# A two-layer transformer block on one core: 128-row contractions, regrouped experts, a reordered first stage and a feed forward one sequence ahead

## The chip, the cores and the metric

The kernel runs on one core of one Trainium2 chip. It is one program for two transformer layers, with all activations kept in on-chip memory (SBUF) between them. The metric is the device time of one launch in microseconds (us), lower is better. Runs of the kernel before took 1084.72, 1108.79 and 1103.42 us; the median is 1103.42.

## What is computed

There are B = 8 sequences of N = 512 tokens with D = 128 channels. Each layer is `x += ga * attention(norm(x)); x += gb * ffn(norm(x))`, where norm is a layer norm scaled and shifted per sequence by vectors made from `c` (the modulation), and ga, gb are gates made from `c` too.

- Layer 0 attention: linear attention, 16 heads, causal, rotary positions.
- Layer 0 ffn: a mixture of 8 dynamic experts (width 64) and a shared one (width 256). Routing in short:

```python
full_logits = x @ gate_w.T                      # T x 9, T = 4096 tokens
# up to four experts by repeated arg-max of the 8 dynamic logits; rw: their normalised weights
mask_dyn = (rw > 0) * (cumsum(rw > 0, axis=0) <= cap)      # capacity: a prefix sum over all tokens
gw = softmax(where(expert_mask == 0, -inf, full_logits))
global_w = concat([rw * sum(gw[:, :8]), gw[:, 8:]]) * expert_mask
y_dyn = (silu(x @ Wg_e.T) * (x @ Wu_e.T)) @ Wd_e.T         # for each expert e
out = sum_e global_w[e] * y_dyn[e] + global_w[8] * y_shared
```

- Layer 1 attention: latent attention, 8 heads, softmax over 512 keys per head.
- Layer 1 ffn: weights replaced by `alpha * sign(w)`, width 512, `out = gelu(h @ bw1.T + b1) @ bw2.T + b2`.

## The kernel before

The program is a row of blocks. Between two blocks all engines meet at a barrier; inside one, each engine has its own instruction list, and semaphores are the only order between engines. Waits are written by hand (`wait_ge`, `then_inc`), so the order on each engine is the order of the code. A 512-token sequence is four tiles of 128 tokens. Values that need more precision than one fp32r pass are split in a high and a low part (`hi`, `lo`), so a projection is two or three matmuls of 128x512 into one bank (`product3`, L1122 to 1126: hi·hi, hi·lo, lo·hi).

1. `prepare` (from L102): loads, the modulation vectors (`ps_col`, L159) and the gate rows (`ps_row`, L165; stored to memory by SP and loaded back, spread over all partitions). POOL fills the zeroed head buffers of both parities (L144, L145). DVE ends with a cast of the `spread` table, a constant of 1 MB that places head channels (L191).
2. `linear_attention` (L207 on): a pipelined loop, one sequence ahead.
3. `routing` (L798): for each sequence stats (DVE), rstd (POOL), xn (DVE), a turn of four transposes (PE, L779), the modulation `hT` and its high part `moe_h_hi` (ACT), the low part (POOL) and the 9 logits (PE, L854).
4. `route` (L891): DVE computes the routing over all 4096 tokens at once in about 40 dependent steps, with a wait for its own semaphore after each (`then`); PE transposes the expert weights meanwhile; ACT has two Exps (L962, L969). The prefix sum over tiles is done on DVE by doubling (L1031, L1032).
5. `expert_layers` (L1068 on): the experts are packed in six units of 128 hidden channels, four dynamic (two experts each) and two shared. For each sequence and unit: gate and up (six matmuls), silu on ACT, product and weighting on DVE, and `down`. The routing weight of each hidden channel comes from a matmul of 64 rows, `e_ps_w <- e_stacked, e_pick` (L1149).
6. `fold_latent`: folds the latent projections.
7. `latent_attention` (L1399 on): `rounds` calls a body with a front sequence and a back one: eight rounds, the first with a front only, then seven of both, then a last one with a back only. Per head h and tile t, PE issues `rough_scores` of the front (L1530: rows 0 to 63 of `q_hi` and `key_hi`, into `a_ps_m`), of which DVE takes each query's largest (`a_top`, L1750), and for the back `scores` (L1539 and L1540, 128 rows), of which ACT takes the exponentials (L1668). POOL sums the exponentials (L1481). `a_ps_m` and `a_ps_s` have two banks each: a rough matmul waits for `a_top` of two steps before. At the end of a round DVE turns the maxima into `a_shift` (L1766, factor −1.0), which SP stores into row 64 of `q_hi`, where the precise scores use it as a shift. Between heads, PE also has the queries of the front (L1514, L1520) and `quad_values` of the back (L1550).
8. `binarise` (L1798): loads the binary weights, takes signs and mean sizes, turns them.
9. `feed_forward` (L1865): a pipelined loop. PE (L1909 to 1923): eight `up` matmuls of a sequence (L1914, L1915), then for each of four quarters q `down` (L1919), with the next sequence's turn (L779) after q = 0. The next sequence's chain is then hT, hi (ACT, L784, L1932), lo (DVE, L1950), up.

## Time and profile before

| what | value |
|---|---|
| runs | 1084.72, 1108.79, 1103.42 us |
| median | 1103.42 us |
| the profiled execution's own time | 1088.85 us |
| its span in the profile | 1087.0 us |
| instructions | 15645 |
| PE, DVE, ACT, POOL busy | 84%, 59%, 41%, 38% of the span |

The profile is one execution. Where the stages lie in it, in us from the start: prepare 0 to 19.3, linear attention to 266.5, routing norms to 307.4, route to 344.4, experts to 494.9 (their first 8.6 us are loads), fold to 505.8, latent attention to 1000.1 (its first round 523.7 to 558.4, the seven full rounds 558.4 to 947.1, the last 947.1 to 1000.1), binarise to 1010.5, feed forward to 1087.0. Busy time is the time in which an engine worked on an instruction; matmuls overlap in PE's pipeline, so what one costs is the distance from its start to the next start. PEclk is the granted clock of TensorE, 1.00 being full.

### The profile page before, as it was taken

Reading aid. Unit: us, or ns where it says so; the run is one execution under the profiler, and the core shown is the slowest. Engines: PE = TensorE matmul, PEld = TensorE weight load, DVE = VectorE, ACT = ScalarE, POOL = GpSimd, SP = SyncE. Lnnn points to the kernel's source line nnn. Section 1 sums busy time; section 2 is a strip of 40 time slices with the busy share of each in tenths; the row PEclk is TensorE's granted clock in tenths of the full one; section 3 lists DMA queues with packets and bytes.
Section 4 is the critical chain, followed back from the end, with each engine's and each line's share of the span. In section 5 each row is a group of like instructions: output and inputs, shape, how many; then the busy total and the mean of one; then the engine's idle time right before and its main releaser. Section 6 shows DMA issues by size and latency. Waiting matters only on the chain. (4 is left out here: it accounts for less than half of the span.)

```text
span 1087.0 us, 15645 instructions
## 1 busy us (share of the span) xinstructions
PE 909.5 (84%) x4858; PEld 531.4 (49%) x4858; DVE 637.2 (59%) x1439; ACT 445.8 (41%) x772; POOL 414.5 (38%) x429
## 2 busy tenths in 40 slices
PE   3688899984632999995999999999999999985676
PEld 2355556563521677774344444444444444333565
DVE  3366666764565454553555767767767676624464
ACT  1434444441320322220235555646464646452544
POOL 6233333321510001011007474747474645573243
PEclk9799999997555999996559999999999999998699
DMA  6311111111001000000000000000000000000011
GB/s 211 87 40 41 40 39 39 40 40 30 14 3 43 8 1 0 0 0 1 0 1 1 2 1 2 1 1 0 1 0 1 1 2 1 2 1 23 0 39 39
DMA packets 24528, 21.53 MB, mean 20 GB/s; under 512 B 6274, under 2 KB 19313, under 8 KB 24218
## 3 DMA queue, kind: packets, MB, share of 16 engines
q1 hardware_dynamic: 24090, 20.73, 7.1%
q8 instruction: 28, 0.46, 0.2%
q0 software_dynamic: 384, 0.13, 0.1%
q14 instruction: 26, 0.21, 0.1%
HBM read 10.22 MB, written 2.11 MB: 11 GB/s over the span
## 5 line engine op out<-in xcount | busy, mean ns | idle before, releaser
L1750 DVE TENSOR_REDUCE a_top<-a_ps_m 128x1 f32<-128x512 f32 x256 | 175.8, 690 | 116.5 <-PE a_ps_m L1530 116.5
L1668 ACT ACTIVATE a_expo<-a_ps_s 128x512 f32<-128x512 f32 x256 | 151.8, 598 | 115.2 <-PE a_ps_s L1540 111.8
L1481 POOL TENSOR_TENSOR a_expo_sum<-a_expo_sum,a_expo 128x512 f32<-128x512 f32 x112 | 143.7, 1283 | 19.2 <-ACT a_expo L1668 8.6
L1530 PE MATMUL a_ps_m<-a_key_hi,a_q_hi 64*128 64x512 f32 x256 | 132.6, 526 | 4.8 <-DVE a_top L1750 2.4
L1539 PE MATMUL a_ps_s<-a_q_both,a_key_hi 128*128 128x512 f32 x256 | 122.5, 478 | 2.1 <-ACT a_expo L1668 2.1
L1481 POOL TENSOR_TENSOR a_expo_sum<-a_expo 128x512 f32<-128x512 f32 x56 | 71.6, 1278 | 120.3 <-ACT a_expo L1668 119.7
L646 DVE TENSOR_TENSOR masked<-ps_e,causal 128x512 f32<-128x512 f32 x128 | 86.1, 683 | 51.6 <-PE ps_e L400 51.3
L1540 PE MATMUL a_ps_s<-a_q_hi,a_key_lo 128*128 128x512 f32 x256 | 101.8, 398 | 0.0
L1530 PEld LDWEIGHTS a_ps_m<-a_key_hi,a_q_hi 64*128 64x128 f32 x256 | 49.8, 197 | 101.5 <-issue 67.7
L1539 PEld LDWEIGHTS a_ps_s<-a_q_both,a_key_hi 128*128 128x128 f32 x256 | 48.4, 189 | 76.7 <-issue 45.0
L400 PE MATMUL ps_e<-q_heads,k_stack 128*128 128x512 f32 x128 | 62.8, 551 | 23.2 <-DMA q_heads<-q_stack 21.6
L1719 DVE RECIPROCAL a_inverse<-a_total 128x64 f32<-128x64 f32 x128 | 66.9, 535 | 23.8 <-ACT a_total L1657 23.8
L1550 PE MATMUL a_ps_v<-a_expo,a_value 128*32 128x512 f32 x512 | 64.8, 602 | 2.5 <-ACT a_expo L1668 2.5
L1192 ACT ACTIVATE e_silu_g<-e_ps_g 128x512 f32<-128x512 f32 x48 | 28.6, 597 | 92.4 <-PE e_ps_g L1126 92.4
L1113 POOL TENSOR_TENSOR x<-e_scaled,x 128x512 f32 (+1 forms) x8 | 10.3, 1285 | 134.0 <-DVE e_scaled L1225 134.0
L1219 DVE TENSOR_TENSOR e_hidden<-e_product,e_ps_w 128x512 f32<-128x512 f32 x48 | 32.9, 686 | 45.7 <-PE e_ps_w L1149 41.8
L1649 ACT ACTIVATE a_q_both<-a_ps_f 128x512 fp32r<-128x512 f32 x64 | 38.2, 598 | 39.7 <-PE a_ps_f L1520 39.7
L1156 PE MATMUL e_ps_y<-moe_down,e_hidden 128*128 128x128 f32 x384 | 53.4, 283 | 0.2 <-DVE e_hidden L1219 0.2
L1156 PEld LDWEIGHTS e_ps_y<-moe_down,e_hidden 128*128 128x128 f32 x384 | 47.8, 192 | 7.8 <-issue 6.2
L1540 PEld LDWEIGHTS a_ps_s<-a_q_hi,a_key_lo 128*128 128x128 f32 x256 | 48.9, 191 | 2.4
L400 PEld LDWEIGHTS ps_e<-q_heads,k_stack 128*128 128x128 f32 x128 | 25.0, 205 | 48.1 <-issue 17.0
L772 DVE TENSOR_SCALAR n_xn<-x,n_moments,n_rstd 128x128 f32 (+1 forms) x96 | 29.6, 371 | 29.2 <-POOL n_rstd L757 29.1
(318 smaller groups left out, 1682.0 us busy)
## 6 DMA issues: line engine op xcount, KB each, us to landing
q_heads<-q_stack SPq DMA_DIRECT2D x128, 64.0 KB, 2.0
x<-in_L_attn_x_dram SPq DMA_DIRECT2D x8, 256.0 KB, 2.8
gates<-gate_scratch SPq DMA_DIRECT2D x1, 2048.0 KB, 7.3
out_dram<-x SPq DMA_DIRECT2D x8, 256.0 KB, 2.3
spread_raw<-in_spread_dram SPq DMA_DIRECT2D x1, 1024.0 KB, 7.4
wmod<-in_L_wmod_dram SPq DMA_DIRECT2D x2, 384.0 KB, 3.6
f_wo<-in_L_attn_W_O_dram SPq DMA_DIRECT2D x1, 512.0 KB
z_w<-in_L_ffn_w_dram SPq DMA_DIRECT2D x2, 256.0 KB
```

The costliest lines, as they stand in the source:

```text
L400: eng.matmul(ps_e[n % 2][:, :], k_stack[:, p, g, c * P:(c + 1) * P], q_heads[:, p, g, :, c * P:(c + 1) * P], start=True, stop=True).then_i ...
L646: eng.tensor_tensor(masked[:, n % MASKED, :].rearrange("p (j n) -> p j n", j=J0), ps_e[n % 2][:, :].rearrange("p (j n) -> p j n", j=J0), c ...
L1156: last = eng.matmul(ps_y[:, t * P:(t + 1) * P], hidden[:, u % 2, t * P:(t + 1) * P], r.down[:, u, :], start=(u == 0 and t == 0), stop=(u = ...
L1481: eng.tensor_tensor(expo_sum[:, h % RING, :], expo[:, h % RING, 0, :] if t == 1 else expo_sum[:, h % RING, :], expo[:, h % RING, t, :], AL ...
L1530: eng.matmul(ps_m[n % 2][:, :], q_hi[0:DKV, p, h, t * P:(t + 1) * P], key_hi[0:DKV, p, :], start=True, stop=True).then_inc(rough, 1)
L1539: eng.matmul(ps_s[n % 2][:, :], key_hi[:, p, t * P:(t + 1) * P], q_both[:, p, h, :], start=True, stop=False)
L1540: eng.matmul(ps_s[n % 2][:, :], key_lo[:, p, t * P:(t + 1) * P], q_hi[:, p, h, :], start=False, stop=True).then_inc(scores_done, 1)
L1550: last = eng.matmul(ps_v[DC * j:DC * (j + 1), :], value[:, p, t, :], expo[:, (4 * quad + j) % RING, t, :], start=(t == 0), stop=(t == T - ...
L1649: eng.activation(q_both[:, p, h, :], ps_f[n % 2][:, :], ACT.Copy).then_inc(emptied[n % 2], 1)
L1668: eng.activation(expo[:, h % RING, t, :], ps_s[n % 2][:, :], ACT.Exp, scale=SCALE).then_inc(expo_done, 1)
L1719: eng.reciprocal(inverse[:, at], total[:, quad, at]).then_inc(inverse_done, 1)
L1750: eng.tensor_reduce(top[:, n:n + 1], ps_m[n % 2][:, :], AX.X, ALU.max).then_inc(top_done, 1)
```

## The change

- Prepare: `spread` is built by eight ACT copies of the identity into a buffer that POOL zeroes; POOL zeroes one parity of the head buffers here and the other in linear attention, after the rstd of sequence 1 (SP's placement of sequence 1 waits for it). Gate rows come before module columns. Semaphores of finished blocks are cleared by `sweep` on POOL in the middle of later stages.
- Experts: three blocks in place of three, cut otherwise. `shared_expert`: norms and logits with the shared expert's gate, up and down of the same sequence beside them. `route`: the routing chain on DVE, with the 32 dynamic gate and up units (4 × 8) on PE beside it; even units' products on POOL, odd ones on DVE between steps of the chain. The prefix sum over tiles is a matmul with a table, `earlier`. `weigh_experts`: the weighting and the down projections, with 128 rows in the weight matmul (`pick` and `stacked` are padded).
- Latent attention: `rough_scores` contracts 128 rows. The upper 64 rows of the operands repeat what the lower have, so the score doubles and the shift's factor is −0.5. `quad_values(0)` of two tiles come together at t = 2. SP loads the binary weights.
- Binarise is part of the feed forward's block. PE goes down(s, q), up(s + 1, q), and the turn of s + 2 after q = 0.

```diff
@@ prepare
-                eng.wait_ge(spread_in, 16)
-                eng.tensor_copy(w.spread[:, :, :, :], spread_raw[:, :, :, :])
...
+                for part, quadrants in enumerate(((0, 2), (1, 3), (0, 1), (2, 3))):
+                    for quadrant in quadrants:
+                        eng.activation(w.spread[:, part, :, :].rearrange("p g (j q d) -> p g j q d", q=4, d=HD0)[:, :, :, quadrant, :],
+                                       k.ident[:, :].rearrange("p (g j d) -> p g j d", g=G0, d=HD0), ACT.Copy)
@@ linear_attention, gpsimd
                 norm_rstd(1)
+                w.zero_heads(eng, 1).then_inc(heads_zero, 1)
+                eng.wait_ge(heads_zero, 1)
+                k.sweep(eng)
@@ shared_expert, tensor (new)
+                for s in range(B):
                     eng.wait_ge(h_done, s + 1)
+                    if s + 1 < B:
+                        norm.tensor_turn(eng, ps_t, s + 1, 1 - s % 2)
+                    eng.wait_ge(h_kept, s + 1)
+                    eng.wait_ge(low_done, s + 1)
+                    gate_up(s, DYN_UNITS)
+                    if s > 0:
+                        down(s - 1, UNITS - 1)
+                    logits(s)
+                    gate_up(s, UNITS - 1)
+                    down(s, DYN_UNITS)
+                    if s < 3:
+                        turn_dyn(s)
@@ route, gpsimd and tensor (new)
+                for n in range(0, B * DYN_UNITS, 2):
+                    s, u = divmod(n, DYN_UNITS)
+                    if n == SPARE * DYN_UNITS:
+                        eng.wait_ge(mask_done, 1)
...
+                    eng.tensor_tensor(r.product(s, u), silu_g[:, n % 4, :], up_kept[:, n // 2 % 2, :], ALU.mult).then_inc(product_done[0], 1)
...
+                for n in range(B * DYN_UNITS):
...
+                    if n == COUNTING:
...
+                        eng.wait_ge(mask_done, 1)
...
+                    if n >= 2:
+                        eng.wait_ge(silu_done, n - 1)
+                    product3(eng, r, ps_g[n % 2], r.gate_hi[:, u, :], r.gate_lo[:, u, :], s).then_inc(gate_done, 1)
+                    if n >= 2 and n % 2 == 0:
+                        eng.wait_ge(up_copied, n // 2)
+                    elif n >= 2:
+                        eng.wait_ge(product_done[1], n // 2)
+                    product3(eng, r, ps_u[n % 2], r.up_hi[:, u, :], r.up_lo[:, u, :], s).then_inc(up_done, 1)
@@ weigh_experts, tensor (new)
+                for s in range(B):
+                    if s + 1 < B:
+                        turn_weights(s + 1)
+                    for u in range(DYN_UNITS):
                         down(s, u)
+                        if s + 1 < B and u > 0:
+                            weigh(s + 1, u - 1)
@@ latent_attention
-                    eng.matmul(ps_m[n % 2][:, :], q_hi[0:DKV, p, h, t * P:(t + 1) * P], key_hi[0:DKV, p, :],
+                    eng.matmul(ps_m[n % 2][:, :], q_hi[:, p, h, t * P:(t + 1) * P], key_hi[:, p, :],
...
-                            if back is not None and h in (4, 5) and t % 2 == 0:
-                                quad_values(back, 1 - p, 0, (h % 2) * 2 + t // 2)
+                            if back is not None and h in (4, 5) and t == 2:
+                                quad_values(back, 1 - p, 0, (h % 2) * 2)
+                                quad_values(back, 1 - p, 0, (h % 2) * 2 + 1)
...
-                        eng.tensor_scalar(shift[:, :], ps_f[TOP % 2][0:HT, 0:P], -1.0, None, ALU.mult).then_inc(emptied[TOP % 2], 1)
+                        eng.tensor_scalar(shift[:, :], ps_f[TOP % 2][0:HT, 0:P], -0.5, None, ALU.mult).then_inc(emptied[TOP % 2], 1)
@@ feed_forward, tensor
-                    for q in range(Q1):
-                        eng.matmul(ps_up[q][:, :], w.sign1T[:, q, :], h_hi[:, p, :], start=True, stop=False)
-                        eng.matmul(ps_up[q][:, :], w.sign1T[:, q, :], h_lo[:, p, :], start=False, stop=True).then_inc(up_done, 1)
-                    for q in range(Q1):
-                        eng.wait_ge(gelu_done, s * Q1 + q + 1)
...
+                for s in range(B):
+                    for q in range(Q1):
+                        down(s, q)
+                        if s + 1 < B:
+                            up(s + 1, q)
+                        if q == 0 and s + 2 < B:
+                            turn(s + 2)
```

PE in the expert stage, two units of the order before: `e_ps_g` and `e_ps_u` are the banks of gate and up, `e_ps_w` that of the weights, `e_ps_y` the result.

```order
L1149 MATMUL e_ps_w<-e_stacked,e_pick 128x512
L1124 MATMUL e_ps_g<-moe_h_hi,moe_gate_hi 128x512
L1125 MATMUL e_ps_g<-moe_h_lo,moe_gate_hi 128x512
L1126 MATMUL e_ps_g<-moe_h_hi,moe_gate_lo 128x512
L1124 MATMUL e_ps_u<-moe_h_hi,moe_up_hi 128x512
L1125 MATMUL e_ps_u<-moe_h_lo,moe_up_hi 128x512
L1126 MATMUL e_ps_u<-moe_h_hi,moe_up_lo 128x512
L1149 MATMUL e_ps_w<-e_stacked,e_pick 128x512
L1156 MATMUL e_ps_y<-moe_down,e_hidden 128x128 x4
```

PE in the route stage of the change, around the counting of tokens, where the gate and up matmuls of units 21 and 22 stand.

```order
L1108 MATMUL r_ps_sums<-r_ones,r_mask 128x128 x2
L1110 MATMUL r_ps_in<-r_mask,r_causal 128x256
L817 MATMUL r_ps_dyn_g<-moe_h_hi,moe_gate_hi 128x512
L818 MATMUL r_ps_dyn_g<-moe_h_lo,moe_gate_hi 128x512
L819 MATMUL r_ps_dyn_g<-moe_h_hi,moe_gate_lo 128x512
L817 MATMUL r_ps_dyn_u<-moe_h_hi,moe_up_hi 128x512
L818 MATMUL r_ps_dyn_u<-moe_h_lo,moe_up_hi 128x512
L819 MATMUL r_ps_dyn_u<-moe_h_hi,moe_up_lo 128x512
L1114 MATMUL r_ps_in<-r_earlier,r_tile_sums 128x256 x2
```

Gate and up have moved from the stage behind the routing into it, and the downs and weights have stayed behind. The same place on DVE, where `L1163` is a product of an odd unit between the steps of the routing chain:

```order
L1202 TENSOR_TENSOR moe_product<-r_index_f,r_experts 128x1024
L1163 TENSOR_TENSOR moe_product<-r_silu_dyn,r_ps_dyn_u 128x512
L1205 TENSOR_TENSOR moe_product<-moe_product,r_slot_w 128x1024
L1163 TENSOR_TENSOR moe_product<-r_silu_dyn,r_ps_dyn_u 128x512
L1207 TENSOR_REDUCE r_rw<-moe_product 128x256
L1208 TENSOR_SCALAR r_mask<-r_rw 128x256
L1210 COPY r_tile_sums<-r_ps_sums 128x256
```

The products stand in the chain's own queue, two of them in the last four steps before the mask. PE in the feed forward before, and after:

```order
L1914 MATMUL d_ps_up<-d_h_hi,b_sign1T 128x512
L1915 MATMUL d_ps_up<-d_h_lo,b_sign1T 128x512
L1919 MATMUL d_ps_y<-b_sign2T,d_hidden 128x128 x4
L779 MATMUL d_ps_h<-ident,n_xn 128x128 x4
L1919 MATMUL d_ps_y<-b_sign2T,d_hidden 128x128 x12
```

```order
L2053 MATMUL d_ps_y<-b_sign2T,d_hidden 128x128 x4
L2045 MATMUL d_ps_up<-d_h_hi,b_sign1T 128x512
L2046 MATMUL d_ps_up<-d_h_lo,b_sign1T 128x512
L794 MATMUL d_ps_h<-ident,n_xn 128x128 x4
L2053 MATMUL d_ps_y<-b_sign2T,d_hidden 128x128 x4
L2045 MATMUL d_ps_up<-d_h_hi,b_sign1T 128x512
L2046 MATMUL d_ps_up<-d_h_lo,b_sign1T 128x512
```

Before, the four pairs of ups stand together ahead of their own sequence's downs, and the turn is that of the next sequence. After, each quarter's down is followed by the same quarter's up of the next sequence, and the turn is that of the sequence after it.

## Rows read from the trace of the kernel before

**Rows 1.** The page, busy time of each engine: us, share of the span, instructions.

```profile
PE 909.5 (84%) x4858; PEld 531.4 (49%) x4858; DVE 637.2 (59%) x1439; ACT 445.8 (41%) x772; POOL 414.5 (38%) x429
```

**Rows 2.** Stretches: from:to, us, busy us of each engine (instructions), PEclk, DMA share, GB/s.

```profile
0.00:19.30 19.30, 5.71 (x26) 4.70 (x26) 7.64 (x9) 1.47 (x2) 17.43 (x7) 1.00 0.66 211
...
266.50:307.40 40.90, 21.58 (x97) 20.39 (x97) 18.73 (x97) 11.43 (x17) 20.15 (x25) 0.50 0.11 30
307.40:344.40 37.00, 6.59 (x22) 4.60 (x22) 31.44 (x152) 5.28 (x9) 0.72 (x3) 0.50 0.01 2
...
353.00:494.90 141.90, 137.59 (x734) 104.41 (x733) 72.58 (x112) 34.58 (x57) 12.13 (x20) 0.99 0.01 2
...
523.70:558.40 34.70, 31.41 (x53) 13.57 (x54) 23.25 (x44) 8.86 (x16) 1.26 (x2) 0.50 0.00 0
558.40:947.10 388.70, 382.83 (x1541) 167.81 (x1544) 259.01 (x464) 220.09 (x383) 216.13 (x184) 0.99 0.00 1
947.10:1000.10 53.00, 39.36 (x209) 18.15 (x208) 22.14 (x37) 21.07 (x38) 34.09 (x28) 0.94 0.00 1
...
1026.20:1067.10 40.90, 32.05 (x226) 28.46 (x224) 26.89 (x77) 20.95 (x30) 19.49 (x25) 1.00 0.11 32
```

**Rows 3.** Timeline of DVE at the end of prepare: start, duration in us, instruction, idle before.

```profile
14.39 4.66 DVE L191 CAST spread<-spread_raw 128x2048 fp32r<-128x2048 f32 x1
```

**Rows 4.** Timeline of PE in the expert stage.

```profile
406.25 1.05 PE L1156 MATMUL e_ps_y<-moe_down,e_hidden 128*128 128x128 f32 x8
407.06 0.48 PE L1124 MATMUL e_ps_g<-moe_h_hi,moe_gate_hi 128*128 x1
...
407.84 0.39 PE L1124 MATMUL e_ps_u<-moe_h_hi,moe_up_hi 128*128 x1
...
408.53 1.05 PE L1156 MATMUL e_ps_y<-moe_down,e_hidden 128*128 128x128 f32 x8
```

**Rows 5.** Timeline of the route stage, the Exp table on ACT and the mask on DVE.

```profile
307.45 1.28 ACT L962 ACT_TABLE_LOAD   x1 [2.03 <-PEq L813]
...
332.60 0.29 DVE L1023 TENSOR_SCALAR r_mask<-r_rw 128x256 f32<-128x256 f32 x1
```

**Rows 6.** Timeline of PE in a full round of latent attention.

```profile
639.89 0.49 PE L1530 MATMUL a_ps_m<-a_key_hi,a_q_hi 64*128 64x512 f32 x1
640.31 0.51 PE L1539 MATMUL a_ps_s<-a_q_both,a_key_hi 128*128 128x512 f32 x1
640.65 0.40 PE L1540 MATMUL a_ps_s<-a_q_hi,a_key_lo 128*128 128x512 f32 x1
640.98 0.49 PE L1530 MATMUL a_ps_m<-a_key_hi,a_q_hi 64*128 64x512 f32 x1
```

**Rows 7.** Timeline of PE in the first round, clock 0.50.

```profile
523.71 0.79 PE L1530 MATMUL a_ps_m<-a_key_hi,a_q_hi 64*128 64x512 f32 x1 [0.69 <-ACT a_q_hi L1644]
524.43 0.79 PE L1520 MATMUL a_ps_f<-a_q_hi,l_minus_upper 128*128 128x512 f32 x1
...
525.58 1.22 PE L1530 MATMUL a_ps_m<-a_key_hi,a_q_hi 64*128 64x512 f32 x2
```

**Rows 8.** Stretches of one full round: heads 0 to 3, head 4, the whole round.

```profile
622.14:641.40 19.26, 19.26 (x57) 9.19 (x56) 14.13 (x24) 13.62 (x24) 14.28 (x12) 1.00 0.01 1
641.40:649.40 8.00, 8.00 (x40) 2.70 (x39) 5.21 (x14) 3.48 (x7) 6.19 (x6) 1.00 0.00 0
...
sum 55.80, PE 54.83 PEld 24.10 DVE 38.65 ACT 31.51 POOL 31.37; mean PE 9.14 PEld 4.02 DVE 6.44 ACT 5.25 POOL 5.23
```

**Rows 9.** Timeline of the feed forward: DVE low part, first up, low part later, downs.

```profile
1017.33 0.69 DVE L1950 TENSOR_TENSOR d_h_lo<-d_hT,d_h_hi 128x512 fp32r<-128x512 f32 x1 [2.68 <-ACT d_h_hi L1932]
1018.17 0.77 PE L1914 MATMUL d_ps_up<-d_h_hi,b_sign1T 128*128 128x512 f32 x1 [2.35 <-DVE d_h_lo L1950]
...
1049.01 1.80 DVE L1950 TENSOR_TENSOR d_h_lo<-d_hT,d_h_hi 128x512 fp32r<-128x512 f32 x1 [0.93 <-ACT d_h_hi L1932]
...
1055.37 2.84 PE L1919 MATMUL d_ps_y<-b_sign2T,d_hidden 128*128 128x128 f32 x24
```

More of the change, by code:

```diff
@@ L156, in _ @@
                 for l in range(2):
+                    for n, chunk in enumerate((2, 5)):
+                        at = (2 * l + n) * D
+                        last = eng.matmul(ps_row[0:B, at:at + D], silu_cT[:, l, :],
+                                          wmod[:, l, chunk * D:(chunk + 1) * D], start=True, stop=True)
+                last.then_inc(rows_done, 1)
+                for l in range(2):
                     for n, chunk in enumerate((0, 1, 3, 4)):
@@ new lines, in down @@
+                def down(s, u):
+                    eng.wait_ge(product_done, s * 2 + u - DYN_UNITS + 1)
+                    if u == DYN_UNITS and s > 0:
+                        eng.wait_ge(y_kept, s)
+                    for t in range(T):
+                        last = eng.matmul(ps_y[:, t * P:(t + 1) * P], product[:, u % 2, t * P:(t + 1) * P], r.down[:, u, :],
+                                          start=(u == DYN_UNITS and t == 0), stop=(u == UNITS - 1), skip_group_check=True)
+                    last.then_inc(down_done, 1)
@@ L860, in _ @@
+                down(B - 1, UNITS - 1)
             @block.scalar
@@ L1174, in _ @@
[L1174 to L1178 removed]
+                        last = eng.matmul(ps_y[s % 2][:, t * P:(t + 1) * P], r.product(s, u)[:, t * P:(t + 1) * P], r.down[:, u, :],
+                                          start=(u == 0 and t == 0), stop=(u == DYN_UNITS - 1), skip_group_check=True)
+                    if u == DYN_UNITS - 1:
+                        last.then_inc(down_done, 1)
@@ L1865, in feed_forward @@
-def feed_forward(nc, a, k, w, out):
-    with ExitStack() as stack:
-        m = Memory(nc, stack)
-        norm = Norm(m, k, 1, SB, CB)
         hT = m.sb("d_hT", [P, 2, N])
@@ L1882, in _ @@
             def _(eng):
-                with eng.Fori(0, B) as s:
+                for s in range(B):
                     eng.wait_ge(x_done, s + 1)
@@ new lines, in down @@
+                def down(s, q):
+                    eng.wait_ge(gelu_done, s * Q1 + q + 1)
+                    if q == 0 and s >= 2:
+                        eng.wait_ge(scaled_done, s - 1)
+                    for t in range(T):
+                        last = eng.matmul(ps_y[s % 2][:, t * P:(t + 1) * P], hidden[:, s % 2, q, t * P:(t + 1) * P], sign2T[:, q, :],
+                                          start=(q == 0 and t == 0), stop=(q == Q1 - 1), skip_group_check=True)
+                    if q == Q1 - 1:
+                        last.then_inc(y_done, 1)
```

1011 lines of the change are left out of this document (570 added, 441 removed).

## The prediction

> **What bounds the kernel now.** I read the page's head first [rows 1]: TensorE (PE) is busy for 84% of the span of 1087.0 us. A share over stages that differ says little, so the second view is the table of stretches [rows 2]. There the reader should see three kinds. In the expert stage (353 to 494.9) and in the seven full rounds of latent attention (558.4 to 947.1) PE is busy for 137.59 of 141.9 and 382.83 of 388.7 us at a clock of 0.99: what PE costs there is the time. In the norm and routing stages (266.5 to 344.4) PE is busy for 28 of 78 us, at 0.50 (1.2 of 2.4 GHz): a serial chain of norms, then one of VectorE (DVE busy 31.44 of 37.0). In the feed forward (1026.2 to 1067.1, five sequences) PE is busy for 32.05 of 40.9: a serial chain again. A timeline inside a stage then gives the price of one step.
>
> **The change, part by part.** All sums are made against the profiled execution, 1088.85 us (span and 1.85 around it); the median of the runs shown, 1103.42, lies 1.3% above it, so a time like the median would add some 12 us to what I forecast.
>
> *Prepare.* It ends now with the cast of the spread table, 14.39 to 19.05 [rows 3], after the gate rows. The cast and its 1 MB transfer go; eight short copies of ScalarE (ACT) run beside the other work. POOL's zeroing halves: its busy 17.43 [rows 2] becomes about half, 8.6, plus 1.7 for the smaller table (an estimate by size). The end is then the gate rows' chain and the module columns, at about 13.3: −5.5 (bounds −4 and −6.5). The other half of the zeroing, 8.6 us, falls into the first sequence of linear attention, where POOL idles once it has handed over the first sequence's operands; I cost it at nothing, and if that cover were short the placement of sequence 1 would be up to 8.6 late. The clears of semaphores that move off the start of the norm stage are in the next term.
>
> *Norm, routing, experts.* Now 40.9 + 37.0 + 8.6 + 141.9 = 228.4 us [rows 2]. After: three stages in which PE's matmuls lie beside the chains. Prices at full clock [rows 4]: three 128x512 matmuls of one form take 0.69 (0.23 each), a down projection 0.81 to its follower, six matmuls and the down 2.28.
> - Shared expert (starts and ends of stages here are estimates from the length of the old starts): start 9.7 (weights, first norm); per sequence a turn 0.67, 12 × 0.232 = 2.78, two downs 2.1 and the logits 1.0, so 6.55, × 8 = 52.4; three dynamic transposes 3.2; some 3 for the stretch before the clock rises. About 68.
> - Route: 32 units of six matmuls, 32 × 1.39 = 44.6. The routing chain must bring the mask before unit 21. Its mask stands 25.2 us after the stage begins (332.60 − 307.4) [rows 5]; ten multiplies of 0.69 put between its steps and the four split operations taken out of it make about 32, when PE has done 29 us: a stall of 3.5. Two changes between Exp and Silu cost two table loads each way, 1.28 each [rows 5], of which I count 3; counting matmuls 2. About 55.
> - Weigh: start 5; per sequence four downs, four picks and a turn, 5.8; end 2.2. About 52, and 2 for the barriers.
> Sum 177: **−51**. Bounds: −7 if PE stays at 1.2 GHz through the first two stages (44 us dearer), −67 if starts and stalls vanish.
>
> The Trainium skill bears on the route stage. In the feed forward DVE's d_h_lo takes 1.80 us beside a POOL add and 0.69 alone [rows 9]. The page "SBUF — State Buffer" (terms: shared port pair) says that DVE with two SBUF inputs and GpSimd exclude each other for whole instructions. By that rule the chain's steps with two SBUF inputs would wait for the 16 products that POOL now makes; it is the fourth rival.
>
> *Latent attention.* A step is three matmuls. In the steady state it takes 0.42 + 0.34 + 0.33 = 1.09 us [rows 6], where three of one form take 0.69 [rows 4]: 0.39 too much, right around the rough scores, which alone have 64 contraction rows. At half clock the same is seen in the open: rough to the next form 0.72, rough to rough 1.22 − 0.79 = 0.43 [rows 7]. So what costs is the change between 64 and 128 rows, not the count of rows. The page "TensorEngine Tiling (Array Packing)", Key Properties, says that a change of tiling mode drains the engine; the row agrees. With 128 rows on both sides the extra goes; the added rows cost nothing, as a pass is priced by its 512 columns. There are 256 rough matmuls. In a round of 55.8 us [rows 8] the pieces are: heads 0 to 3 19.26 (PE busy 19.26, DVE 14.13) and head 4, which also carries work of the sequence behind, 8.00 (DVE 5.21); heads 5 to 7 and a tail follow. PE alone would give heads 0 to 3 about 16 × 0.39 = 6.2 less, 13.1. But DVE needs 14.13 in it, and ACT's exponentials answer each step by hand (a_top and a_expo each wait for a matmul and are waited for two steps on): I take 16, −3.3; heads 4 and 5 −1.4 each (the quad values in pairs save two changes more), heads 6 and 7 −0.6 together, hardly anything in the tail. **−6.4** to −6.8 a round, taken as −6.4, × 7 = **−45**. Bounds: −4.3 each (−30) if the handshake holds the rounds; −9.8 each (−69) if the fullest engine of each piece sets it: 19.26 − 14.13 = 5.1, and the 12 steps of heads 4 to 6 by 0.39, 4.7. The first round, 34.7 us at half clock [rows 2], has 32 roughs; changes of 0.29 around each group of them: −6 (−2 to −9). The last round (53 us) has no roughs and stays. The four loads of the binary weights on SP find it empty.
>
> *Binarise and feed forward.* Now 1087.0 − 1000.1 = 86.9 us. The weights are there beforehand and the first norm runs beside the signs: the first up at +8.5 (an estimate) instead of +18 (1018.17 − 1000.1) [rows 9]. Then PE has, per sequence, a turn 0.67, eight ups 1.86 and 32 down matmuls, 24 of which take 2.84 [rows 9], with their changes 4.2: 6.7 instead of 8.17 (40.9/5). The chain stats, rstd, xn, turn, hT, hi, lo is a sequence ahead and no longer in it. 8.5 + 4 + 7 × 6.7 + the last down, finish and store 8.7 + 1 for the table of Gelu = 69: **−18** (−12 if the chain still binds half the sequences; −20). What now ends last is PE with gelu right behind (4 × 0.6 plus 1.4 of modulation, 3.9 of 6.7).
>
> Sum: −5.5 − 51 − 6 − 45 − 18 = −125.5; **963 us**.
>
> **Rivals.**
> 1. *The change of form is not the price* (the gap belongs to the operands of the rough scores). Against it stand [rows 6, 7]; for it, that no row shows a 128-row rough. The rounds stay: 963 + 51 = 1014. Chance 0.07.
> 2. *The rounds turn to a handshake of DVE, ACT and PE* (for: a_top and a_expo are each waited for in turn; DVE's 14.13 of 16): 963 + 15 = 978. Chance 0.17. Its mirror image, *PE or DVE full*, −9.8 a round: 963 − 24 = 939. Chance 0.16.
> 3. *The new first stages stay at 1.2 GHz*, as the stages they replace do [rows 2], because the waits for norms and products leave PE idle too often. 963 + 44 = 1007. Chance 0.08.
> 4. *POOL's products stop the routing chain*: at most 16 × 1.1 = 18, likelier 5 to 10, and the feed forward similarly 3: 963 + 12 = 975. Chance 0.10.
> 5. *Slower*: the latent rounds fall to 1.2 GHz, as the first round has it in spite of PE busy 31.41 of 34.7 [rows 2]. Once PE gains enough that DVE or ACT binds, it idles in each step; if the clock falls, a step of three costs 3 × 0.43 = 1.3 against 1.09, the rest of a round doubles, and a round is 76 instead of 49. It decides from about four rounds on: 7 × 27 = 189, 1152 us. Against it: the last round, where PE is busy for far less, still had its clock, and the feed forward at 32.05 of 40.9 shows 1.00 [rows 2]. Chance 0.015.
>
> **How the numbers follow.** The forecast itself has 0.405. Its own unknowns (the stall in the route, the starts of stages, 16 for heads 0 to 3) are some ±15. Rivals 2 and 4 lie within; to leave out no more than 0.2 the range reaches to 928 below (the mirror of 2 with its own spread) and to 1000 above, leaving out rivals 1, 3, 5 and a little of each tail. A time of 1066 or more would be within 2% of the profiled execution (2% is about what a measurement tells from no change); only rival 5 or two mishaps together reach it: faster 0.97, same 0.015, slower 0.015.
>
> **What would show it.** Right: the rough's start to the next matmul is 0.23 to 0.3 instead of 0.42, a_shift to a_shift is about 49.4; the stretch from the end of linear attention to the fold about 177 with PE at 0.9 or more in its later two thirds; one sequence of feed forward every 6.7; the spread cast absent and linear attention beginning near 14. Wrong: the rough still at 0.42 (rival 1), DVE or ACT named before most rough matmuls with rounds above 51 (rival 2), half clock in the shared stage (rival 3), DVE's two-input steps of 1.8 us in the route (rival 4), half clock after the first round (rival 5).

## The result

The changed kernel took 937.18 us, the median of four runs (934.95 to 943.15), against 1094.07 for the kernel before in the same comparison: a ratio of 0.865 with a 95% interval of 0.858 to 0.872. The ratio compares fast runs alone; of the four of the kernel before, these are the ones of 1084.20 and 1084.72 us, and the other two, 1103.42 and 1108.79, are in a slower state. The forecast was 963, with a range of 928 to 1000. Its profiled execution took 936.28 us with a span of 934.4, 152.6 below that of before; the sum had said 125.5.

The page's first lines after:

```profile
span 934.4 us, 15172 instructions
PE 799.5 (86%) x4856; PEld 532.9 (57%) x4856; DVE 619.3 (66%) x1403; ACT 454.8 (49%) x830; POOL 449.0 (48%) x454
PEclk9889899999859999997689999999999999987799
```

PE is busy for 86% of a span that is 14% shorter, so 110 us of its own busy time went. Stretches of the changed kernel (from:to, length, busy us of PE, its weight loads, DVE, ACT and POOL with the number of instructions, granted clock, DMA share, GB/s), against [rows 2]:

```profile
0.00:13.10 13.10, 5.73 (x26) 4.73 (x26) 3.05 (x8) 3.06 (x10) 10.63 (x8) 1.00 0.55 158
...
260.40:273.00 12.60, 5.93 (x21) 5.01 (x22) 7.39 (x34) 4.63 (x9) 5.83 (x9) 0.50 0.35 94
273.00:323.90 50.90, 49.43 (x319) 44.35 (x318) 33.30 (x91) 18.39 (x30) 14.55 (x17) 0.95 0.00 1
323.90:360.00 36.10, 30.82 (x126) 23.25 (x126) 30.97 (x130) 22.54 (x35) 15.74 (x12) 1.00 0.04 10
360.00:380.20 20.20, 17.63 (x76) 13.84 (x76) 10.02 (x24) 12.38 (x19) 6.89 (x6) 1.00 0.00 1
...
456.06:483.50 27.44, 21.79 (x53) 11.68 (x54) 23.02 (x44) 8.86 (x16) 1.26 (x2) 0.76 0.00 0
483.50:807.10 323.60, 309.34 (x1541) 179.88 (x1544) 248.14 (x465) 206.19 (x383) 218.23 (x184) 0.99 0.01 1
...
878.00:918.00 40.00, 35.57 (x253) 31.29 (x253) 29.13 (x75) 24.73 (x35) 22.78 (x31) 1.00 0.12 34
```

| stage | before | after | difference | forecast |
|---|---|---|---|---|
| prepare | 19.3 | 13.1 | −6.2 | −5.5 |
| linear attention | 247.2 | 247.3 | +0.1 | 0 |
| norm, routing, experts | 228.4 | 166.7 | −61.7 | −51 |
| of it: shared expert, route, weigh | | 63.5, 56.3, 46.9 | | 68, 55, 52 (+2) |
| fold and start of latent attention | 28.8 | 29.0 | +0.2 | 0 |
| first round | 34.7 | 27.4 | −7.3 | −6 |
| seven full rounds | 388.7 | 323.6 | −65.1 | −45 |
| last round | 53.0 | 54.3 | +1.3 | 0 |
| binarise and feed forward | 86.9 | 73.0 | −13.9 | −18 |

What the reader should see: in the stretch 260.4 to 273 the clock is 0.50, as in the stages that it replaces, but from 273 on PE has the shared expert's work beside the chain, and the clock stands at 0.95 to 1.00. The two stages whose chains had PE at 1.2 GHz and 28 of 78 us busy are gone as stages of their own.

A step of three matmuls in a full round after, PE's timeline, to be read against [rows 6]:

```profile
585.44 0.39 PE L1702 MATMUL a_ps_m<-a_key_hi,a_q_hi 128*128 128x512 f32 x1
585.67 0.39 PE L1711 MATMUL a_ps_s<-a_q_both,a_key_hi 128*128 128x512 f32 x1
585.90 0.40 PE L1712 MATMUL a_ps_s<-a_q_hi,a_key_lo 128*128 128x512 f32 x1
586.13 0.40 PE L1702 MATMUL a_ps_m<-a_key_hi,a_q_hi 128*128 128x512 f32 x1
...
586.85 0.40 PE L1702 MATMUL a_ps_m<-a_key_hi,a_q_hi 128*128 128x512 f32 x1
587.27 0.50 PE L1711 MATMUL a_ps_s<-a_q_both,a_key_hi 128*128 128x512 f32 x1
```

The starts are 0.23 apart, rough or not: 585.44 (rough), 585.67, 585.90, 586.13 (rough). A step is 0.70 instead of 1.09. Once per head there is a longer distance, 586.85 to 587.27, of which more below.

### The profile page after: what moved, and what is told of

Same layout as the page of the kernel before. It is cut to its first block and busy times, and to the rows that moved or that the text cites. A ratio compares the mean times of both kernels' runs of the same rounds, so it can differ in the third digit from the quotient of the medians.

```text
span 934.4 us, 15172 instructions
## 1 busy us (share of the span) xinstructions
PE 799.5 (86%) x4856; PEld 532.9 (57%) x4856; DVE 619.3 (66%) x1403; ACT 454.8 (49%) x830; POOL 449.0 (48%) x454
## 5 line engine op out<-in xcount | busy, mean ns | idle before, releaser
L1923 DVE TENSOR_REDUCE a_top<-a_ps_m 128x1 f32<-128x512 f32 x256 | 167.0, 667 | 60.7 <-PE a_ps_m L1702 60.1
L1841 ACT ACTIVATE a_expo<-a_ps_s 128x512 f32<-128x512 f32 x256 | 148.7, 604 | 79.7 <-PE a_ps_s L1712 75.4
L1702 PE MATMUL a_ps_m<-a_key_hi,a_q_hi 128*128 128x512 f32 x256 | 108.9, 429 | 13.1 <-DVE a_top L1923 9.9
L1711 PE MATMUL a_ps_s<-a_q_both,a_key_hi 128*128 128x512 f32 x256 | 111.3, 435 | 3.1 <-ACT a_expo L1841 2.7
L1702 PEld LDWEIGHTS a_ps_m<-a_key_hi,a_q_hi 128*128 128x128 f32 x256 | 49.9, 195 | 43.9 <-DVE a_top L1923 24.4
L787 DVE TENSOR_SCALAR n_xn<-x,n_moments,n_rstd 128x128 f32<-128x128 f32 (+1 forms) x96 | 41.8, 496 | 16.3 <-POOL n_rstd L772 16.3
L770 POOL TENSOR_SCALAR n_var_eps<-n_moments 128x4 f32<-128x4 f32 x24 | 5.5, 228 | 82.6 <-DVE n_moments L781 82.6
L1817 ACT ACTIVATE a_q_hi<-a_ps_f 128x512 fp32r<-128x512 f32 x64 | 38.2, 596 | 7.4 <-PE a_ps_f L1686 7.4
L1096 POOL TENSOR_TENSOR moe_product<-r_silu_dyn,r_up_kept 128x512 f32<-128x512 f32 x16 | 22.4, 1402 | 33.3 <-ACT r_up_kept L1142 33.3
L439 PE MATMUL ps_o<-masked,v_heads 128*32 128x128 f32 x1024 | 36.1, 284 | 1.1 <-DVE masked L661 1.1
```

Source lines behind the costliest of these rows:

```text
L787: last = eng.tensor_scalar(self.xn[:, p, t, :], self.k.x[:, s, t, :], self.moments[:, p, t, 0:1], self.rstd[:, p, t:t + 1], ALU.subtract, ...
L1702: eng.matmul(ps_m[n % 2][:, :], q_hi[:, p, h, t * P:(t + 1) * P], key_hi[:, p, :], start=True, stop=True).then_inc(rough, 1)
L1711: eng.matmul(ps_s[n % 2][:, :], key_hi[:, p, t * P:(t + 1) * P], q_both[:, p, h, :], start=True, stop=False)
L1817: eng.activation(q_hi[:, p, h, :], ps_f[n % 2][:, :], ACT.Copy).then_inc(q_hi_done, 1)
L1841: eng.activation(expo[:, h % RING, t, :], ps_s[n % 2][:, :], ACT.Exp, scale=SCALE).then_inc(expo_done, 1)
L1923: eng.tensor_reduce(top[:, n:n + 1], ps_m[n % 2][:, :], AX.X, ALU.max).then_inc(top_done, 1)
```

## The experiments

The question with the most time in it is why the rounds gained 65 us and not 45, and whether the change of form is the cause at all. Theory A: it is the change between 64 and 128 rows, alone. Theory B: the order of the quad values and other parts share in it.

**One part alone.** The kernel before with 128 rows in the rough scores.

```diff
-                    eng.matmul(ps_m[n % 2][:, :], q_hi[0:DKV, p, h, t * P:(t + 1) * P], key_hi[0:DKV, p, :],
+                    eng.matmul(ps_m[n % 2][:, :], q_hi[:, p, h, t * P:(t + 1) * P], key_hi[:, p, :],
...
-                        eng.tensor_scalar(shift[:, :], ps_f[TOP % 2][0:HT, 0:P], -1.0, None, ALU.mult).then_inc(emptied[TOP % 2], 1)
+                        eng.tensor_scalar(shift[:, :], ps_f[TOP % 2][0:HT, 0:P], -0.5, None, ALU.mult).then_inc(emptied[TOP % 2], 1)
```

> The kernel before with one edit: the rough scores contract 128 rows (and the shift's factor is -0.5 to match). Theory A, the change between 64 and 128 contraction rows is what costs, and it alone made the rounds short: seven rounds of about 46.2 us as in the changed kernel (a_shift to a_shift), first round 27 to 30 instead of 34.7, span about 1087 - 65 - 7 = 1015, ratio about 0.93. Theory B, the pairing of the quad values and the later stages' order gave a good part of it: rounds of 49 or more, span above 1035.

Measured: 1019.02 us, ratio 0.929 (0.918 to 0.940); the profiled execution had a span of 1021.7. The seven rounds took 324.9 us (557.2 to 882.1), 46.4 each, the changed kernel's 46.2. Two stretches of this kernel, the first round from 3.4 us after its first rough on, and the seven full ones:

```profile
530.00:557.20 27.20, 23.13 (x48) 12.91 (x48) 21.11 (x42) 7.78 (x14) 1.26 (x2) 0.54 0.00 0
557.20:882.10 324.90, 314.18 (x1541) 177.18 (x1544) 248.91 (x465) 206.82 (x383) 218.00 (x184) 0.99 0.01 1
```

This edit of two lines is worth 63.8 us in the full rounds, and 4 in the first, which takes 30.6 from its first rough (526.6) to its end. That is near half of the whole gain, and the other changes to latent attention add almost nothing to it in the rounds.

**The same part undone.** The changed kernel with the diff above in reverse.

> The changed kernel with the rough scores back on 64 rows (factor -1.0). Theory A: rounds back at 54 to 55.8 us (the pairs of quad values save 1 us at most), first round about 34 at a granted clock near 0.50, span 934 + 60 to 72 = 994 to 1006. Theory B: rounds of 50 or less, span below 965.

Measured: 1015.09 us, ratio 0.918 (0.903 to 0.933); the four runs took 1002.88, 1008.14, 1022.04 (the profiled one) and 1022.34. Full rounds take 55.2 us but for the first of them; the round with a front only takes 34.7. A step again, and stretches of this execution, whose first full round lies in the first three:

```profile
640.94 0.49 PE L1702 MATMUL a_ps_m<-a_key_hi,a_q_hi 64*128 64x512 f32 x1
641.36 0.51 PE L1711 MATMUL a_ps_s<-a_q_both,a_key_hi 128*128 128x512 f32 x1
...
642.03 0.49 PE L1702 MATMUL a_ps_m<-a_key_hi,a_q_hi 64*128 64x512 f32 x1
```

```profile
493.30:503.00 9.70, 9.70 (x20) 4.53 (x20) 2.50 (x5) 3.26 (x5) 0.75 (x1) 0.50 0.01 2
503.00:520.00 17.00, 17.00 (x30) 7.89 (x29) 5.70 (x9) 7.35 (x14) 7.64 (x6) 0.50 0.00 0
520.00:540.00 20.00, 20.00 (x35) 9.00 (x33) 7.26 (x17) 8.78 (x16) 10.20 (x9) 0.50 0.00 1
540.00:563.50 23.50, 23.23 (x99) 9.22 (x99) 14.09 (x27) 12.20 (x22) 10.21 (x8) 0.94 0.00 0
563.50:618.70 55.20, 54.26 (x228) 24.43 (x227) 38.51 (x71) 31.51 (x55) 31.39 (x27) 1.00 0.01 1
```

The step is 1.09 again, 640.94 to 642.03, 0.42 of it to the first start behind the rough. The second fence is something neither theory had: in this execution the first full round, 493.3 to 563.5, took 70.2 us, because the clock stood at 0.50 for its first 47 us though PE was busy without a gap. That is 15 us over its neighbours, so without it this execution would have taken about 1007. It shows what rival 5 would have cost, and that it can happen in a single round: here it came with 64-row matmuls, after a first round at half clock. In none of the twelve profiled executions whose rough scores have 96 or 128 rows did it come; no full round of theirs took more than 47 us. But the kernel before, with 64 rows and a first round at 0.50 too, had full clock again 10 us into its first full round. Whether the form or chance keeps it away isn't settled by one such case.

**Does any change of the number of rows cost, or only that between 64 and 128?** 96 rows for the rough scores, and a small scale for the exponentials, as the maxima are no longer the right ones.

```diff
-                    eng.matmul(ps_m[n % 2][:, :], q_hi[:, p, h, t * P:(t + 1) * P], key_hi[:, p, :],
+                    eng.matmul(ps_m[n % 2][:, :], q_hi[0:96, p, h, t * P:(t + 1) * P], key_hi[0:96, p, :],
...
```

> The changed kernel with rough scores over 96 rows and the exponentials' scale made small: its maxima are not those of the reference, the time alone is read. If what costs is that a 64-row matmul puts the array in another configuration than a 128-row one, 96 rows need the full one: the rough matmul's start to the next start is 0.23 us and rounds are 46.2. If any change of the number of rows costs, it is 0.3 to 0.42 and a round is 50 to 56.

```profile
601.99 0.39 PE L1702 MATMUL a_ps_m<-a_key_hi,a_q_hi 96*128 96x512 f32 x1
602.22 0.42 PE L1711 MATMUL a_ps_s<-a_q_both,a_key_hi 128*128 128x512 f32 x1
602.48 0.39 PE L1712 MATMUL a_ps_s<-a_q_hi,a_key_lo 128*128 128x512 f32 x1
602.71 0.39 PE L1702 MATMUL a_ps_m<-a_key_hi,a_q_hi 96*128 96x512 f32 x1
```

601.99 to 602.22 is 0.23, and the full rounds took 46.5 on the mean (490.38 to 815.68 for seven). 96 against 128 rows costs nothing, where 64 against 128 costs 0.39 in each step. If every change of the number of rows cost something, 96 would have. So the price belongs to 64 rows beside 128; other numbers were not measured. The Trainium skill's page "TensorEngine Tiling (Array Packing)" has a sentence that fits: it lists row tilings of 32, 64 and 128 rows, and under Key Properties says that changing the tiling mode drains the engine. The runs agree with it, at 0.39 us for going there and back; that it is a drain is the page's reading, the runs show the price alone.

**Does it hold elsewhere?** The routing weights' matmul in the weighing stage, back on 64 rows.

```diff
-                    eng.matmul(ps_w[u][:, :], pick[:, u, :], stacked[:, s % 2, :], start=True, stop=True).then_inc(weight_done, 1)
+                    eng.matmul(ps_w[u][:, :], pick[0:64, u, :], stacked[0:64, s % 2, :], start=True, stop=True).then_inc(weight_done, 1)
```

> The changed kernel with the routing weights' matmul (pick) back on 64 of its 128 rows in the stage that weighs the experts, everything else as it is. If the price of a change between 64 and 128 rows is general, each of the 32 picks that stands between 128-row matmuls costs some 0.3 to 0.4 us more: the stage, 46.9 us, becomes 55 to 58, or less if PE has slack there (DVE busy 31 of 42.6). If the price belongs to the rough scores' operands alone, it stays at 46.9.

The same piece of PE's timeline, a pick and the eight records of a down projection, of the changed kernel and then of this one:

```profile
398.72 0.48 PE L1332 MATMUL e_ps_w<-e_stacked,e_pick 128*128 128x512 f32 x1
399.04 1.05 PE L1339 MATMUL e_ps_y<-moe_down,moe_product 128*128 128x128 f32 x8
399.85 0.48 PE L1332 MATMUL e_ps_w<-e_stacked,e_pick 128*128 128x512 f32 x1
```

```profile
395.01 0.49 PE L1332 MATMUL e_ps_w<-e_stacked,e_pick 64*128 64x512 f32 x1
395.43 1.16 PE L1339 MATMUL e_ps_y<-moe_down,moe_product 128*128 128x128 f32 x8
396.52 0.50 PE L1332 MATMUL e_ps_w<-e_stacked,e_pick 64*128 64x512 f32 x1
```

From pick to pick 1.13 before the edit and 1.51 after it, 0.38 more. From the first pair copied to the fold's first operation on DVE the stage takes 55.8 instead of 46.2, 9.6 more. Two of a sequence's four picks stand one behind the other, so a sequence has three trips there and back: it takes 6.06 instead of 4.94, 1.12 more, which is three times 0.38. So the price holds in a second place, with other operands, and PE has no slack there that would hide it.

**What holds the rounds now?** In the changed kernel DVE is busy for 6.65 of the last 6.67 us before a_shift (615.20 to 621.87), and by its 14.13 of before [rows 8] it would be full in heads 0 to 3 too. (It isn't quite. In the changed kernel DVE's operations in these heads last 13.68 us together, but one starts up to 0.1 us before the one ahead of it has ended: a_top starts at 587.49 and lasts 0.68, and the reciprocal behind it starts at 588.08. So its busy time is 12.14 of 14.68, 583.26 to 597.94, and 3.29 in a head of 3.55. The 3.53 of 3.55 in the expectation below, which is 14.13 shared over four heads, is too high.) Theory E: DVE sets the round. Theory F: PE, with handshakes. First DVE's reciprocals were moved to where it idles. The diff shows the tables of the places; the loops that read them are left out.

```diff
-                INVERT_0 = [(5, 3), (6, 1), (6, 2), (6, 3), (7, 0), (7, 1), (7, 2), (7, 3)]
+                INVERT_0 = [(5, 2), (5, 2), (5, 2), (5, 2), (6, 0), (6, 1), (6, 2), (6, 3)]
+                INVERT_1 = [(0, 1), (1, 1), (2, 1), (3, 1), (3, 3), (4, 2), (4, 2), (4, 2)]
...
```

> The changed kernel with DVE's reciprocals (a_inverse) moved out of the heads in which DVE is full: three of eight from heads 0 to 3 into head 4 and all eight of heads 5 to 7 into heads 5 and 6, where the trace of the changed kernel has DVE idle for 2.05 us beside the quad values. Theory E, DVE sets the round now (heads 0 to 3: 3.53 busy of 3.55 per head, the end of a round 6.65 of 6.67): heads 0 to 3 at 3.3 us each and the last head's steps at 0.7 to 0.8 instead of 1.0, a round 46.2 -> 43.5 to 44.5, span down by 12 to 19. Theory F, the handshake of PE and ACT on the scores sets it: rounds within 0.5 us of 46.2.

Measured: 939.16 us (one run), rounds of 46.2. Nothing gained. Then the maxima over half of the keys, with a small scale for the exponentials again:

```diff
-                                eng.tensor_reduce(top[:, n:n + 1], ps_m[n % 2][:, :], AX.X, ALU.max).then_inc(top_done, 1)
+                                eng.tensor_reduce(top[:, n:n + 1], ps_m[n % 2][:, 0:N // 2], AX.X, ALU.max).then_inc(top_done, 1)
...
```

> The changed kernel with the largest of each query's rough scores taken over 256 of 512 keys, and the exponentials' scale made small: its result is not the reference's, the time alone is read. a_top falls from 0.67 to about 0.42 us, DVE's work per round by 8. Theory E: rounds fall to what PE alone takes, 42 to 43.5. Theory F: they stay at 46.

Measured: 919.94 us (one run), rounds of 45.1. DVE lost 7 to 8 us of work in each and the round 1.1, neither the 2.7 or more of theory E nor the nothing of theory F; the most of the rest is a first round of 21.9 instead of 27.4. The clock was higher in that round too, 0.85 against 0.76, so the two causes are not told apart there. Times of single heads, from one first precise matmul to that of the next head, in one steady round of each kernel:

| kernel | 0 | 1 | 2 | 3 | 4 | 5 | 6 |
|---|---|---|---|---|---|---|---|
| before | 5.07 | 4.81 | 4.82 | 4.81 | 8.00 | 8.81 | 5.19 |
| before, 128 rows | 4.01 | 3.55 | 3.56 | 3.55 | 6.82 | 7.43 | 3.91 |
| changed | 4.01 | 3.55 | 3.56 | 3.56 | 7.41 | 7.11 | 3.78 |
| changed, 64 rows | 5.07 | 4.81 | 4.81 | 4.82 | 7.65 | 8.46 | 5.19 |
| reciprocals moved | 4.01 | 3.55 | 3.55 | 3.55 | 7.42 | 7.11 | 3.77 |
| half of the keys | 4.01 | 3.54 | 3.57 | 3.56 | 6.71 | 7.11 | 3.77 |

Head 7 and what follows it up to a_shift, not in the table, fell from 6.34 to 5.63 by the change and to 5.34 with half of the keys. A head of 3.55 stays whatever is taken off DVE. It is 14 matmuls of 0.232, 3.25, and 0.3 of a stall around the last step's precise scores. There ACT has its copy `a_q_hi` between two exponentials (577.20 in this last kernel); the exponential behind it ends at 578.29, and the precise score that waits for a bank starts at 578.34. So the trace puts the stall down to ACT's order; an edit of it was not tried. Theory E falls for heads 0 to 3. In head 4 and the tail DVE's maxima are worth the 1.0 us that the table and these numbers show. Who PE waited for, in six full rounds each (us in total, times, longest), the changed kernel and then the one with half of the keys:

```profile
PE a_ps_m L1702 <- DVE a_top L1923: 3.2, 5, 0.6
...
PE a_ps_v L1722 <- ACT a_expo L1841: 1.3, 6, 0.3
```

```profile
PE a_ps_v L1722 <- ACT a_expo L1841: 3.8, 6, 0.7
```

The waits for a_top vanish, and those for ACT's last exponentials rise from 1.3 to 3.8: of the little that DVE held, a part is handed to ACT. PE is what is nearly full, busy for 44.75 of the 46.62 us of a steady round. The table also says what pairing the quad values is worth: with 64 rows heads 4 and 5 fall from 16.81 to 16.11, with 128 rows they rise from 14.25 to 14.52.

**The feed forward.** It gained 13.9 instead of 18. The ups of three sequences start at 883.80, 891.12 and 898.74: 7.5 us each where 6.7 was forecast. Of the seven distances from one sequence's ups to the next, four are 7.3 to 7.6, and the mean is 6.93. DVE and POOL there:

```profile
894.26 2.45 DVE L787 TENSOR_SCALAR n_xn<-x,n_moments,n_rstd 128x128 f32<-128x128 f32 x4 [1.65 <-POOL n_rstd L772]
896.63 0.68 DVE L2145 TENSOR_TENSOR d_scaled<-d_ps_y,d_gate_alpha 128x512 f32<-128x512 f32 x1
897.34 0.69 DVE L2150 TENSOR_TENSOR x<-d_scaled,x 128x512 f32<-128x512 f32 x1
897.95 0.68 DVE L2133 TENSOR_TENSOR d_h_lo<-d_hT,d_h_hi 128x512 fp32r<-128x512 f32 x1
```

```profile
894.13 0.46 POOL L2026 TENSOR_TENSOR d_gate_alpha<-b_alpha,gates 128x128 f32<-128x128 f32 x1
894.54 0.46 POOL L2027 TENSOR_TENSOR d_gate_b<-b_b,gates 128x128 f32<-128x128 f32 x1
895.08 1.28 POOL L2030 TENSOR_TENSOR x<-x,d_gate_b 128x512 f32<-128x512 f32 x1
```

The normalisation n_xn takes 2.45 us beside POOL's three operations, and 1.11 where POOL rests. Of its four operations the third starts at 895.01 and takes 1.44 instead of 0.34: it ends when POOL's addition does, at 896.4. Behind it in DVE's queue stand scaled, x and the low part, and PE's next ups wait for the low part. Theory C: DVE's order is what costs. Theory D: the handshake of PE and ACT.

```diff
                 for s in range(B):
                     if s + 3 < B:
-                        normed(s + 3)
+                        norm.vector_stats(eng, s + 3, (s + 3) % 2)
                     if s >= 1:
                         finish(s - 1)
                     if s + 2 < B:
                         low(s + 2)
+                    if s + 3 < B:
+                        eng.wait_ge(norm.turned, s + 2)
+                        norm.vector_normalise(eng, s + 3, (s + 3) % 2)
```

> The changed kernel with DVE's work in the feed forward in another order: the next stats, then finish of the last sequence, the low part, and the normalisation last, so that the low part no longer stands behind a normalisation of 2.4 us. In the trace of the changed kernel a sequence takes 7.5 us and PE waits for scaled and for lo. Theory C, DVE's order behind POOL is what kept the feed forward from PE's pace: 6.6 to 6.8 us per sequence, the stage 73.0 -> 67 to 69, span about 929. Theory D, PE and ACT's handshake (gelu after up, down after gelu) sets 7.5: no change within 1 us.

Measured: 932.33 us (931.08 to 934.48), ratio 0.851 (0.842 to 0.861). From the first sign on ACT to the end it takes 65.8 instead of 72.6, and a sequence takes 5.87, less than the 6.6 to 6.8 expected. The same stretch with POOL's addition all but gone, DVE's order as it was:

```diff
-                    eng.tensor_tensor(k.x[:, s, :, :], k.x[:, s, :, :],
-                                      gate_b2[:, p, :].unsqueeze(1).to_broadcast([P, T, D]), ALU.add).then_inc(pre_done, 1)
+                    eng.tensor_tensor(k.x[:, s, 0, 0:8], k.x[:, s, 0, 0:8], gate_b2[:, p, 0:8], ALU.add).then_inc(pre_done, 1)
```

> The changed kernel with POOL's addition of the gated bias to x cut to 8 columns in the feed forward, so that term is left out of the result. In the trace of the changed kernel DVE's normalisation takes 2.4 us there beside this addition, 1.11 elsewhere. If the two engines keep each other from memory, it falls to 1.1 to 1.6 and a sequence takes 6.7 to 7.0 instead of 7.5 us, with DVE's order unchanged. If the 2.4 us come from something else, nothing changes.

```profile
894.42 1.35 DVE L787 TENSOR_SCALAR n_xn<-x,n_moments,n_rstd 128x128 f32<-128x128 f32 x4 [1.65 <-POOL n_rstd L772]
895.69 0.68 DVE L2144 TENSOR_TENSOR d_scaled<-d_ps_y,d_gate_alpha 128x512 f32<-128x512 f32 x1
```

```profile
880.00:920.00 40.00, 39.34 (x289) 36.29 (x290) 24.53 (x79) 27.48 (x39) 16.75 (x34) 1.00 0.14 41
```

n_xn falls to 1.35, and the stage to 66.9, PE busy for 39.34 of 40 as against 35.57 in the changed kernel. So both are shown: POOL's addition holds DVE's normalisation up, and it costs time because the low part stands behind the operation that is held. In the other order n_xn takes 2.5 still and the sequence is no longer for it.

**The same between POOL and the routing chain.** POOL's products in the route stage replaced by zeros.

```diff
-                    eng.tensor_tensor(r.product(s, u), silu_g[:, n % 4, :], up_kept[:, n // 2 % 2, :], ALU.mult).then_inc(product_done[0], 1)
+                    eng.memset(r.product(s, u), 0.0).then_inc(product_done[0], 1)
```

> The changed kernel with the 16 products that POOL makes in the route stage replaced by a write of zeros, which reads nothing, so those experts' part is left out of the result. In the changed kernel the mask stands 36.4 us after the stage's start, 4 later than forecast. If POOL's reads hold up DVE's chain, the mask comes 3 or more us earlier and the stage falls from 56.3 to about 52 to 53. If the chain is late through its waits for the odd units' matmuls and silus, both stay within 1 us.

Measured: 933.88 us (one run). The mask stands at 355.6, 32.8 after the stage's start, instead of 36.4. Steps of DVE's chain and the mask in the changed kernel, and L1205 and the mask in this one (start, duration):

```profile
343.12 2.19 DVE L1182 SCALAR_TENSOR_TENSOR moe_product<-moe_product 128x1024 f32<-128x1024 f32 x1
...
352.82 1.16 DVE L1200 TENSOR_TENSOR r_slot_w<-r_slot_w,r_total_inv 128x128 f32<-128x128 f32 x1
...
355.88 1.82 DVE L1205 TENSOR_TENSOR moe_product<-moe_product,r_slot_w 128x1024 f32<-128x1024 f32 x1
...
360.33 0.29 DVE L1208 TENSOR_SCALAR r_mask<-r_rw 128x256 f32<-128x256 f32 x1
```

```profile
351.37 1.22 DVE L1205 TENSOR_TENSOR moe_product<-moe_product,r_slot_w 128x1024 f32<-128x1024 f32 x1
...
355.55 0.30 DVE L1208 TENSOR_SCALAR r_mask<-r_rw 128x256 f32<-128x256 f32 x1
```

The step with two inputs from memory, L1205, takes 1.82 beside POOL and 1.22 without. Four more steps of the chain are longer beside POOL: L1177 1.54 for 0.42, L1182 2.19 for 1.23, L1185 1.57 for 1.22, L1200 1.16 for 0.29. The five add up to 3.9, and the mask is 3.6 later, so these steps, and not the waits for the odd units, are the whole of the delay. POOL is held too: two of its products take 2.27 and 2.09 instead of 1.29. The stage takes 52.7 instead of 56.3.

**Both rearrangements, and a last pair.**

> Both rearrangements of DVE together, that of the feed forward (e4_ff_order) and that of the reciprocals (e5_inverts). They lie in different stages, so the gains add: 6 and, by theory E, 12 to 19: median about 937 - 22 = 915 (theory F: 931).

Measured: 931.9 us, ratio 0.852 (0.840 to 0.864), what e4_ff_order alone had, as the reciprocals bring nothing.

> The changed kernel once more, as the partner of e13_order_singles on the same chip: a median of about 937 us; seven rounds of 46.2 to 46.6, heads 4 and 5 at 7.4 and 7.1 us, feed forward from the first sign to the end 72.6.

> The changed kernel with DVE's order of e4_ff_order and the quad values of heads 4 and 5 issued singly again (t = 0 and t = 2), as before the change. In e1_before_rough128, which has them singly, heads 4 and 5 took 6.82 and 7.43 us, together 0.27 less than in the changed kernel. If pairing pays only while the rough scores change the form, the rounds are 46.2 - 0.3 and this kernel is 6 + 2 us below e12_after_again, a ratio between them near 0.991; if pairing pays by itself, it is 4 us below or less.

Measured on one chip, six runs each: the changed kernel 939.33 (936.96 to 941.07), ratio to before 0.864 (0.861 to 0.866); the one with DVE's order and single quad values 930.91 (926.12 to 937.09), 0.856 (0.851 to 0.862). That is 8.4 us less, though the two intervals touch, and a ratio of 0.991 between the medians, as expected, but not for the reason given there. The feed forward's part is 66.0 against 72.5; the full rounds are 46.6 in both, as what heads 4 and 5 win heads 6 and 7 lose again. So pairing is worth nothing with 128 rows. In the two profiled executions the first round took 27.5 against 30.6, with a clock of 0.76 against 0.53, and nothing in the edit touches that round; that is where the other 3 us are, which the expectation had from the pairing. The best kernel found is the changed one with DVE's order in the feed forward, by the 6.5 us that the stage shows.

## Why the prediction was right or wrong

- *Prepare, −5.5*: −6.2. The last thing is now the columns on DVE at 11.80, then linear attention at 13.1. The second half of the zeroing was hidden: linear attention takes 247.3 against 247.2.
- *Norm, routing, experts, −51*: −61.7. The plan was right and the terms too dear: the shared stage 63.5 for 68 (its start 12.6 for 9.7, but 50.9 for eight sequences with transposes, which I had put at 58.6), the weighing 46.9 for 52 and 2 of barriers (a sequence took 4.94, which I had put at 5.8). Two of my sums are also added up wrongly: the terms of the route give 53.1, not 55, and those of the weighing 53.6, not 52. The route came as priced, 56.3 for 55, with its mask later, 36.4 for 32: rival 4 holds in kind, is worth 3.6 in this stage, and was hidden in the time by terms that were too dear. Rival 3, the clock, did not come: 0.95 from 273 on.
- *The price of the form*, [rows 6, 7]: right, and shown by one edit each way, at 96 rows and in another stage. Rival 1 is out. That the price is one of a change of configuration rests on 96 rows behaving as 128.
- *Seven rounds, −45*: −65.1. This is the step that failed. "I take 16" for heads 0 to 3 was a guess between PE's 13.1 and the old 19.26, drawn by DVE's 14.13 of busy time and by a handshake. They took 14.7 after 19.5 (table of heads), −4.8 for −3.3, and heads 6 and 7 with the tail gave 2.1 where I had 0.6; heads 4 and 5 gave 2.3 for 2.8. DVE's 14.13 was no floor: its operations overlap when they follow each other closely. With DVE's work cut by 7 to 8 us a head took 3.55 still, so DVE did not set it; the stall that is left is 0.3 a head. In the total it was the mirror of rival 2, to which I gave 0.16: its −9.8 a round stands against −9.3 measured. That is in part luck. For heads 0 to 3 its −5.1 came from DVE's 14.13, which doesn't bind, and for heads 4 to 6 it had −4.7 where the rounds show −3.7, and nothing for head 7 and the tail, which gave 0.7.
- *Quad values in pairs, part of −1.4 each for heads 4 and 5*: worth 0.7 a round with 64 rows, −0.3 to 0 with 128. A saving from having fewer changes is gone when the change costs nothing; I had counted both.
- *First round, −6*: −7.3 in this execution, −4 to −7 in the others that compute all of it; it depends on when the clock rises. With 96 rows and the clock at 0.50 throughout it took 31.0, so the form's part is 3.7 and the rest is the clock's.
- *Feed forward, −18*: −13.9. The 4 us that are missing have three parts: the first up came at +9.6 for +8.5, a sequence took 6.93 on the mean for 6.7 (1.6 over seven), and what follows the last sequence's first up took 14.9 for 13.7. The term of 6.7 hides two errors of opposite sign. PE's own pace is the 5.87 of the other order, and the contention with POOL, which I left out of the sum, comes on top. I had it in [rows 9], and named it for the route, but gave the feed forward 3 us for it under a rival and left DVE's order unread. The two experiments give 6.8 (the order) and 5.7 us (POOL's addition) for it.
- *Rival 5*, slower: not in the changed kernel, but seen for one round with 64 rows, 70.2 us for 55.2.

The whole is 27 us more than the sum of the parts said. The rounds missed by 20 and the expert stages by 11 in the same direction, and the feed forward by 4 in the other.

The Trainium skill's page "SBUF — State Buffer" says in its terms that the loser of the shared port pair blocks for the whole instruction, rather than sharing. The rows agree with a block of about that length: d_h_lo [rows 9] is 1.1 us longer beside a POOL operation of 1.27, and the third operation of n_xn 1.1 longer beside one of 1.28. L1205 is only 0.6 longer, but it starts at 355.88, when the POOL product that began at 355.34 has 0.74 left. Where POOL only wrote, in e11_pool_memset, L1205 was not held.

## What to carry to other kernels

Look at the distance from one matmul's start to the next where forms change: two matmuls of equal columns that are 0.42 apart instead of 0.23 point to a change between 64 and 128 contraction rows, and padding the smaller contraction to 96 or 128 rows cost nothing here. Where PE is busy all the time and another engine nearly so, that engine's busy time is no safe floor, as operations that follow closely overlap; taking work off it tests in one run whether it binds. In a stage that runs ahead, put on each engine what the next stage of the pipeline waits for before what only the one after it needs, above all where DVE and POOL both work on memory.
